# Attention with the maximum as the exponential's bias, copies on VectorE, and another order of work

**Profile.** One profiled execution on the slowest core, in us unless ns is written; L12 is line 12 of the kernel. 1 busy time (PEld: TensorE's weight loads), 2 busy tenths in 40 slices (PEclk: granted clock), 3 DMA queues, 4 the chain that ended last, 5 costly groups with the idle time before them and its releaser, 6 DMA issues.

```text
span 413.8 us, 9606 instructions
## 1 busy us (share of the span) xinstructions
PE 354.6 (86%) x3339; PEld 304.9 (74%) x3339; DVE 289.2 (70%) x536; ACT 203.1 (49%) x490; POOL 107.1 (26%) x174
## 2 busy tenths in 40 slices
PE   4969889999999999999987412999999999999992
PEld 2647667777767777767664311999999999999992
DVE  1955678887777777777666580487878787787881
ACT  1552155555555454555544210465756566565650
POOL 4531422221111111111000032023332524233312
PEclk9999899999999999999996555999999999999998
DMA  6382179800000000000000309756565756564100
GB/s 172 107 252 72 44 245 350 270 17 31 12 18 18 23 23 23 23 23 23 23 25 23 126 15 375 268 188 223 196 239 180 257 160 254 177 242 139 64 2 0
DMA packets 24998, 50.89 MB, mean 123 GB/s; under 512 B 2206, under 2 KB 15239, under 8 KB 24847
## 3 DMA queue, kind: packets, MB, share of 16 engines
q1 hardware_dynamic: 21351, 42.15, 31.1%
q0 software_dynamic: 2816, 7.64, 5.4%
q10 hardware_dynamic: 808, 0.79, 0.7%
HBM read 44.37 MB, written 7.21 MB: 125 GB/s over the span
## 4 chain that ended last, share of the span: by engine, by line
PE 67%; ACT 12%; DVE 9%; DMA 6%; issue 3%; SPq 1%; POOL 1%; DVEq 0%; ACTq 0%; POOLq 0%
PE bank L1012 18%; PE bank L1025 14%; PE bank L831 7%; ACT w_ring L668 6%; PE bank L950 4%; PE bank L898 4%; PE bank L916 3%; PE bank L837 3%; ACT w_ring L674 3%; DMA work<-token_rows,from_row 3%; PE bank L957 3%; PE bank L908 2%; PE bank L770 2%; PE bank L876 2%; DMA experts<-in_x_dram 2%
## 5 line engine op out<-in xcount | busy, mean ns | idle before, releaser
L1012 PE MATMUL bank<-work,w_ring 128*128 128x128 f32 x704 | 83.1, 277 | 0.0
L1012 PEld LDWEIGHTS bank<-work,w_ring 128*128 128x128 f32 x704 | 81.7, 194 | 0.0
L716 ACT ACTIVATE w_up<-experts 128x1024 fp32r x42 | 42.1, 1049 | 48.6 <-PE bank L1025 39.6
L728 ACT ACTIVATE work<-bank,b1T 128x128 f32<-128x128 f32 x176 | 49.9, 365 | 25.3 <-PE bank L1012 25.3
L674 ACT ACTIVATE w_ring<-w_ring 114x456 f32<-114x456 f32 x64 | 37.2, 581 | 47.1 <-DVE w_ring L1201 47.0
L1348 DVE TENSOR_TENSOR w_low<-experts,w_up 128x1024 fp32r<-128x1024 f32 x42 | 49.4, 1218 | 0.6 <-issue 0.6
L1025 PE MATMUL bank<-w_up,act_up 128*128 128x256 f32 x168 | 49.2, 293 | 0.0
L876 PE MATMUL bank<-ident,w_ring 114*114 114x114 f32 x256 | 36.1, 274 | 14.3 <-ACT w_ring L674 14.2
L554 POOL DMA_INDIRECT work<-token_rows,from_row x22 | 23.2, 1055 | 95.0 <-DVE work L1361 90.7
L1025 PE MATMUL bank<-w_up,act_low 128*128 128x256 f32 x168 | 47.4, 282 | 0.0
L1025 PE MATMUL bank<-w_low,act_up 128*128 128x256 f32 x168 | 47.4, 282 | 0.0
(11 more groups left out here) (162 smaller groups left out, 597.6 us busy)
## 6 DMA issues: line engine op xcount, KB each, us to landing
w_ring<-in_L_ffn_w_dram SPq DMA_DIRECT2D x22, 1024.0 KB, 5.0
experts<-in_L_ffn_w_dram SPq DMA_DIRECT2D x8, 1024.0 KB, 12.3
token_rows<-work SPq DMA_DIRECT2D x16, 228.0 KB
experts<-in_x_dram SPq DMA_DIRECT2D x3, 576.0 KB, 7.1
rows_room<-in_txt_dram SPq DMA_DIRECT2D x1, 1232.0 KB
attn_w<-in_L_ffn_b_dram SPq DMA_DIRECT2D x1, 1024.0 KB, 6.3
experts<-in_L_tok_W_proj_dram ACTq DMA_DIRECT2D x2, 384.0 KB, 4.0
experts<-in_L_attn_w_attn_dram SPq DMA_DIRECT2D x1, 768.0 KB, 7.2
```

The lines of the kernel that those rows point to most:

```text
L716: act.activation(w2_up[:, part, :], w2_sb[:, bass.ds(e, 1), part, :], ACT.Copy)\
L728: ins = act.activation(actT[:, par, c, :], bank[2 * par + c // 4][:, c % 4 * 128:(c % 4 + 1) * 128], ACT.Gelu, bias=b1T[:, bass.ds(e * FC ...
L1012: ins = pe.matmul(bank[2 * par + n][:, j * 128:(j + 1) * 128], w1_now[:, slot, c, f * 128:(f + 1) * 128], blkT[:, par, c, :], start=(c == ...
```

**Old kernel.**

| what | us |
|---|---|
| time, median of 3 (lowest to highest) | 417.17 (416.95 to 418.1) |
| profiled execution, its time / its span | 415.67 / 413.8 |
| busy over the span: TensorE, VectorE, ScalarE, GpSimd | 354.6, 289.2, 203.1, 107.1 |
| 100.6 to 212.0, ten steps of attention: TensorE, VectorE, ScalarE busy | 101.8, 80.4, 59.3 |
| 212.0 to 240.0, last step and router: TensorE, VectorE, ScalarE busy | 17.3, 17.4, 8.7 |
| mean granted clock of TensorE | 0.946 |

**Computes.**

```python
def _layernorm(x): ...                       # over the 256 channels, eps 1e-5
# x: (16, 3, 96, 96) images, txt: (16, 77, 256)
h = patch_embedding(x)                       # 16x16 patches -> LN(768) -> @ W_proj + b -> LN(256), cls, + pos: 37 rows
h = jnp.concatenate([h, txt], axis=1)        # (16, 114, 256)
...
# attention on _layernorm(h), 16 heads of 16 channels
qkv = jnp.einsum('btc,oc->bto', x, w_attn)
attn = jnp.einsum('bhqd,bhkd->bhqk', q, k) * DK ** (-0.5)
attn = jnp.where(mask, -jnp.inf, attn)       # causal
attn = jax.nn.softmax(attn, axis=-1)
out = jnp.einsum('bhqk,bhkd->bhqd', attn, v)
h = h + jnp.einsum('btc,oc->bto', out, w_proj)
...
# mixture of 8 experts on _layernorm(h), the best one for each token
expert_idx = argmax(softmax(x_flat @ gate_w)); expert_w = its probability
h = h + expert_w * (gelu(x_flat @ w1[e] + b1[e], exact) @ w2[e] + b2[e])
```

**Patch.** The diff does the following.

- In attention, VectorE no longer subtracts the maximum from the scores. It scales the maximum by -1/4 into a small tile (`shift_of`), and ScalarE reads the scores from PSUM with one exponential for each head, sixteen a step, with that tile's column as the bias.
- The copies of the transposed probabilities go from ScalarE to VectorE, spread between the residual, the statistics and the normalisation for the router; the fourth stands behind the normalisation.
- VectorE takes the maximum of the first group ahead of the output's multiplication. TensorE transposes the router's input behind the scores, does the projection ahead of the logits, transposes the first group of probabilities ahead of the value projection, and the next input ahead of the second group. The logits and the transposed input have other places in PSUM.
- In the patch stage TensorE's last transposes stand ahead of the second patch matmul, loads for the second norm and of the attention weights are queued at other points, and the first two images' statistics are separate groups.
- At the end of attention the early ranks stand behind the last logits on TensorE, and VectorE chooses the experts of the first fifteen images after the last normalisation.

```diff
@@ -66,7 +66,7 @@
     HALF = B // 2
     TILES = G
     WP = G // 2
-    PROJ, LOGITS = EC * T, EC * T + E
+    PROJ, LOGITS = EC * T, 2 * EC * T
     token_rows = nc.dram_tensor("token_rows", [B * T, 2 * E], F32)
     patch_rows = nc.dram_tensor("patch_rows", [G, R, E], F32)
@@ -180,6 +180,7 @@
         mv2 = sb("mv2", [T, 2, 2])
         rs2 = sb("rs2", [T, 2, 2])
         smax = sb("smax", [T, PAIRS, HG])
+        shift = sb("shift", [T, PAIRS, HG])
         logits = sb("logits", [T, B, X])
         lmax = sb("lmax", [T, B])
         lexp = sb("lexp", [T, B, X])
@@ -329,10 +330,9 @@
-        LN1_EARLY, PEELED = 2, 4
-        later = -(-(B - 2 * LN1_EARLY) // PEELED)
-        LN1_GROUPS = [range(2 * n, 2 * n + 2) for n in range(LN1_EARLY)] + \
-            [range(n, min(n + later, B)) for n in range(2 * LN1_EARLY, B, later)]
+        LN1_EARLY, PEELED = 3, 4
+        later = -(-(B - 4) // PEELED)
+        LN1_GROUPS = [range(0, 1), range(1, 2), range(2, 4)] + [range(n, min(n + later, B)) for n in range(4, B, later)]
         PATCH_LOADS = 16 * (PC // C)
         Z_LOADS = 16 * 5
@@ -372,7 +372,7 @@
             xv = x.rearrange("b c (h p) w -> c b h (p w)", p=PS)
             for c in range(C):
                 sp.dma_start(px[:, c, :], xv[c]).then_inc(ld_x[c], 16)
-            sp.wait_ge(ld_patch, PATCH_LOADS)
+            sp.wait_ge(ld_x[C - 1], 16)
             for dst, vec in ((b_patch_bc, b_patch), (ln2_g_bc, ln2_g), (ln2_b_bc, ln2_b)):
                 sp.dma_start(dst, vec.partition_broadcast(R)).then_inc(ld_z, 16)
             pos_v = pos_emb[0:1, 1:1 + G * G, :].rearrange("a (h u v) e -> v a h u e", u=WP, v=2)
@@ -380,6 +380,8 @@
             for v in range(2):
                 sp.dma_start(pos_bc[v * half:(v + 1) * half, :, :], pos_v[v].to_broadcast([HALF, G, WP, E]))\
                   .then_inc(ld_z, 16)
+            sp.wait_ge(ld_patch, PATCH_LOADS)
+            sp.wait_ge(ld_z, Z_LOADS)
             sp.dma_start(w_nat[:, 0:3 * EC, :], w_attn.rearrange("(m p) e -> p m e", p=128)).then_inc(ld_nat, 16)
             sp.dma_start(w_nat[:, 3 * EC:, :], w_proj.rearrange("(m p) e -> p m e", p=128)).then_inc(ld_nat, 16)
             sp.dma_start(cls_pos[:, 0, :], cls_token[0]).then_inc(ld_cls, 16)
@@ -527,10 +529,12 @@
                 pool.tensor_tensor(xn[:, par, :], xn[:, par, :],
                                    rs1[:, n, 0:1].to_broadcast([T, E]), ALU.mult).then_inc(xn_ready, 1)
-            for n in range(LN1_EARLY):
-                ln1_rstd(n)
-                tile_rstd(TILES - 2 + n)
-            pool.wait_ge(xn_ready, LN1_EARLY)
+            ln1_rstd(0)
+            ln1_rstd(1)
+            tile_rstd(TILES - 2)
+            ln1_rstd(2)
+            tile_rstd(TILES - 1)
+            pool.wait_ge(xn_ready, 2)
             def attention(s, par):
                 ahead, b = entry(s + 2), entry(s - 1)
@@ -628,7 +632,7 @@
                 act.wait_ge(xnT_ps, n + 1)
                 if not early(n, 2):
                     act.wait_ge(v_ps, n - 1)
-                act.activation(xnT[:, par, :, :], OX[:, 0:EC * T].rearrange("p (k t) -> p k t", k=EC),
+                act.activation(xnT[:, par, :, :], V[:, E:E + EC * T].rearrange("p (k t) -> p k t", k=EC),
                                ACT.Copy).then_inc(xnT_copied, 1)
             def copy_q(n):
@@ -643,8 +647,10 @@
                 act.activation(k_pair[:, :, v, :], A[:, EC * T:2 * EC * T].rearrange("p (c t) -> p c t", c=EC),
                                ACT.Identity, scale=in_pair[:, v:v + 1]).then_inc(k_copied, 1)
-            def copy_v(n, par):
+            def copy_v(n, par, more=True):
                 act.wait_ge(v_ps, n + 1)
+                if more:
+                    act.wait_ge(xnT_ps, n + 2)
                 if not early(n, 2):
                     act.wait_ge(pv_ps, n - 1)
                 act.activation(v_pad[:, par, :, 0:4:3, :],
@@ -661,18 +667,14 @@
             def attention(s, par):
                 f, n, m, r = entry(s), entry(s + 1), entry(s + 2), entry(s - 2)
-                def copy_pT(g):
-                    act.wait_ge(pT_ps, NG * f + g + 1)
-                    if g == 0 and not early(f, 1):
-                        act.wait_ge(pv_ps, f)
-                    act.activation(probsT[:, g, :, :, :],
-                                   bank[2 + g][0:T, 0:HG * T].rearrange("p (c v t) -> p c v t", c=EC, v=2),
-                                   ACT.Copy).then_inc(pT_copied, 1)
                 def exponentiate(g):
                     act.wait_ge(shifted, NG * f + g + 1)
-                    act.activation(probs[:, g, :, :], probs[:, g, :, :], ACT.Exp, scale=float(DK) ** -0.5)\
-                       .then_inc(exp_done, 1)
+                    if g == 0 and not early(f, 1):
+                        act.wait_ge(pT_ps, NG * f)
+                    for h in range(HG):
+                        ins = act.activation(probs[:, g, h, :], bank[2 + g][0:T, h * T:(h + 1) * T], ACT.Exp,
+                                             bias=shift[:, g, h:h + 1], scale=float(DK) ** -0.5)
+                    ins.then_inc(exp_done, 1)
                 if r is not None:
                     act.wait_ge(x2T_ps, r + 1)
@@ -681,22 +683,15 @@
                     act.activation(x2T[:, :, :], A[:, 0:EC * T].rearrange("p (k t) -> p k t", k=EC),
                                    ACT.Copy).then_inc(x2T_copied, 1)
                 if f is not None:
-                    exponentiate(0)
-                    exponentiate(1)
-                    copy_pT(0)
-                    exponentiate(2)
-                    copy_pT(1)
-                    exponentiate(3)
-                    copy_pT(2)
-                if m is not None:
-                    copy_xnT(m, par)
-                if f is not None:
-                    copy_pT(3)
+                    for g in range(NG):
+                        exponentiate(g)
                 if n is not None:
                     copy_q(n)
                     copy_k(n, 0)
                     copy_k(n, 1)
-                    copy_v(n, 1 - par)
+                    copy_v(n, 1 - par, more=m is not None)
+                if m is not None:
+                    copy_xnT(m, par)
             attention_steps(act, attention)
@@ -799,8 +794,8 @@
             patch_mm(0)
             patch_T(3)
             patch_T(4)
+            patch_T(5)
             patch_mm(1)
-            patch_T(5)
             patch_mm(2)
             pe.wait_ge(pg_ready, 1)
             weight_T(0)
@@ -820,7 +815,7 @@
             def norm_T(n, par):
                 pe.wait_ge(xn_ready, n + 1)
                 for k in range(EC):
-                    ins = pe.transpose(OX[:, k * T:(k + 1) * T], xn[:, par, k * 128:(k + 1) * 128],
+                    ins = pe.transpose(V[:, E + k * T:E + (k + 1) * T], xn[:, par, k * 128:(k + 1) * 128],
                                        ident[0:T, 0:T])
                 ins.then_inc(xnT_ps, 1)
@@ -876,18 +871,17 @@
                         ins = pe.transpose(bank[2 + g][0:T, i * T:(i + 1) * T], probs[:, g, i, :], ident[0:T, 0:T])
                     ins.then_inc(pT_ps, 1)
-                def next_mask(g):
-                    pe.wait_ge(pT_copied, NG * f + g + 1)
-                    mask(g)
-                if r is not None:
-                    if f is not None:
-                        pe.wait_ge(k_copied, 2 * f + 2)
+                def normed_T(r, par):
                     pe.wait_ge(x2n_ready, r + 1)
                     for k in range(EC):
                         ins = pe.transpose(A[:, k * T:(k + 1) * T], x2[:, par, k * 128:(k + 1) * 128],
                                            ident[0:T, 0:T])
                     ins.then_inc(x2T_ps, 1)
+                def next_mask(g):
+                    pe.wait_ge(pT_copied, NG * f + g + 1)
+                    mask(g)
                 if f is not None:
                     pe.wait_ge(q_copied, f + 1)
@@ -900,37 +894,37 @@
                                             start=False, stop=(c == EC - 1))
                             if c == EC - 1:
                                 ins.then_inc(scores_ps, 1)
-                if r is not None:
-                    pe.wait_ge(x2T_copied, r + 1)
-                    if b is not None:
-                        pe.wait_ge(o_done, b + 1)
-                    for k in range(EC):
-                        ins = pe.matmul(O[0:T, LOGITS:LOGITS + X], x2T[:, k, :], gate_sb[:, k, :],
-                                        start=(k == 0), stop=(k == EC - 1))
-                    ins.then_inc(logit_ps, 1)
+                if r is not None and f is not None:
+                    normed_T(r, par)
                 if b is not None:
                     pe.wait_ge(o_done, b + 1)
-                    if f is None:
-                        pe.wait_ge(logit_kept, r + 1)
                     for k in range(EC):
                         ins = pe.matmul(O[0:T, PROJ:PROJ + E], oT[:, k, :], w_projT[:, k, :],
```

(95 more changed lines are left out.)

**Estimate beforehand.** The prediction took VectorE's order of work in the attention step to bind. From 417 us it added 15 for fifteen longer steps and took off 3 outside the loop: 429 us, 80% range 410 to 440.

**Effect.** Change in run time: +5.1%.

The changed kernel takes 438.67 us (median of 4; 437.32 to 440.28) where the kernel before takes 417.4 beside it: ratio 1.0509, 95% interval 1.0465 to 1.0554. It is slower by 21 us, inside the predicted range and further out than the predicted 429.

The account below looks back on a forecast made before the run.

Parts of the forecast that it names:

- The serial chain behind the second transpose: Attention step: copy 1, logits and aggregation, GpSimd's root, normalisation, copy 3 in series; row sums at 124.4 instead of 123.45, +1.0 us.
- The maximum ahead of the product: Attention step, VectorE: the maximum ahead of the output's multiplication holds the projection back by some 0.4 us.
- The exponentials do not bind: Attention step, ScalarE: sixteen exponentials, at most 0.37 us each, need under 6 us and run beneath the projections.
- +15 over the fifteen steps that have all parts: Attention loop: each step 1.0 us longer, so 15 us more over fifteen steps.
- Outside the loop: Savings of 3 us: patch eviction hidden (-1.3), a first norm alone (-0.5), early ranks behind the last logits (-1).
- The way to the other side: Attention: GpSimd wait overlaps, VectorE never ends last, TensorE's 10.2 us a step binds, about 404 us; chance of faster 0.18.

**Why the prediction was right in direction and 10 us short.**

**Main cause.** The changed kernel is slower because VectorE, which now copies the transposed probabilities, makes the fourth copy only behind the router's normalisation, and that waits for GpSimd's reciprocal root. The row sums of every step wait for this copy. With the fourth copy moved ahead of the normalisation and nothing else touched, the kernel took 417.05 us beside 418.12 for the kernel before; the changed kernel had taken 438.67 beside 417.4. The regular period between row sums fell from 12.29 to 11.18 us. A second delay lies in series on the same chain: the first maximum ahead of the output's multiplication, 0.85 us a step. With both delays taken out the step is 10.32 us, shorter than the 11.11 of the kernel before, so the rest of the change gains about 0.8 us a step and the two delays outweigh it. The Trainium skill says in "PSUM — Partial Sum Buffer", section "Engine vs sequencer instructions", that the queues of ScalarE, VectorE and GpSimd are strictly first in, first out. The trace agrees: the fourth group was transposed at 122.60, VectorE stood idle 0.41 us for GpSimd, and the copy began at 124.22.

**The serial chain behind the second transpose: right.** The prediction summed copy, logits and aggregation, GpSimd's root, normalisation and copy to a step 1.0 us longer. Measured are 1.18 us (12.29 against 11.11). Its start was put right too: the second transposes were to end near 121.3 on a scale on which the row sums start at 112.30; in the measured step they start at 112.58, and the copy that waits for the second transposes starts at 121.86, so 9.28 us behind the row sums where 9.0 had been put. The 0.28 is no more than what the maximum, in the next paragraph, was put too low by.

**The maximum ahead of the product: right in kind, half the size.** It was put at 0.4 us. With the product moved back in front and nothing else, the projection starts 0.8 us earlier, the period falls from 12.29 to 11.44 and the time to 426.05 us. The prediction gives no working for the 0.4. In the changed kernel's timeline VectorE waits 0.46 us for the scores, the maximum takes 0.63, and only then comes the product.

**The exponentials do not bind: right here, but it was no property of theirs.** Sixteen exponentials were put at under 6 us a step; they take 4.05. The Trainium skill gives in "ScalarE: Activation LUTs", section "What ACT_TABLE_LOAD costs", 280 ns plus 0.833 ns an element for an activation whose bias is a column, and an overlap of 93 ns between neighbours. By that page it would be 375 ns alone and 282 from start to start, an estimate; the trace has 404 and about 245 (four exponentials take 1.10 us, eight 2.08), and the measurement decides. But with the bias exponential alone put into the kernel before, the time was 457.06 us. There ScalarE's third and fourth groups stand behind copies that wait for TensorE, and by the timeline their longer time comes out on the step: 0.9 us from the scores to the next row sums. Another 1.6 us a step are TensorE at the lower clock behind the longer waits.

**What failed: "+15 over the fifteen steps that have all parts".** The sum took all steps to be alike, each 1.0 us longer. The fifteen periods grew by 25.4 us, and 14.2 of that lies in the first four. Two things had been left out. First, in four steps VectorE also does the first norm's statistics of three images. In the kernel before they ran beside ScalarE's tail; once VectorE ends last, their 1.3 us lie on the path. Second, behind the longer waits TensorE was granted 1.2 GHz instead of 2.4 in three steps: from the row sums to the router's transposes 4.57, 5.57 and 4.53 us where it is 3.01 at full clock, 5.6 us together. With the statistics moved to the end of the step the kernel took 428.49 us, almost the predicted 429: the first four periods fell from 58.07 to 47.83 us, the fifteen together were 15.1 us longer than before, as the sum had it, and of all the row sums only the last took longer than at the full clock (1.25 us for 0.98). So the term of the sum that failed is the one for the first four steps: about 4 us put, 14.2 measured. (The prediction calls ten steps of 111.4 us the attention loop; all fifteen periods take 165.4. The sum goes by fifteen, so nothing hangs on it.)

**Outside the loop: about right.** A saving of 3 us was expected. The first row sums came 2.8 us earlier, the stretch from the last row sums to the indices of the first gather was 1.4 us shorter, and the rest 0.7 us longer: 3.5 us saved. Single parts of these were not tested, so whether each was sized rightly stays open.

**The way to the other side: not impossible, only not this order.** The prediction named TensorE's busy time as the bound, about 404 us, if VectorE never ended last. With both of VectorE's orders turned (product first, fourth copy ahead of the normalisation) the kernel took 405.01 us with a period of 10.32. That it lies so near 404 is in part luck: by the prediction's own terms, 15 steps of 10.2 us instead of 11.15 and 3 us saved outside, it would be about 400.

**What to carry to other kernels.**

Before moving work to an engine with time to spare, write out its program in order and mark what another engine waits for: anything that waits on a third engine belongs behind those instructions. One copy behind such a wait cost 22 us here, and with it ahead of the wait the kernel took no longer than before the change. Once an engine ends last, its side work can come out on the time, also what only some steps have; so sum the odd steps apart from the regular ones. And a part that is harmless in one order (exponentials ahead of copies) can cost 36 us in another, so price it in the order it will stand in.

**What the runs showed of the hardware that was not expected.**

- **TensorE's clock fell behind longer waits.** With the bias exponential alone, the row sums of every step but the first took 1.75 us for 0.98 (granted clock 0.50 in the step looked at), 1.6 us a step; TensorE had been busy 2.36 of the 4.29 us before them. In a regular step of the changed kernel it had been busy 2.19 of 3.70 us and kept the full clock; in a long step 1.24 of 3.77 and lost it. With the first norm's statistics moved away, the waits shrank and the low stretches early in attention were gone. Behind such a wait TensorE took up to 2.6 us more, from the row sums to the router's transposes 5.57 us where it is 3.01.
- **Short activations overlap well.** Exponentials of 114x114 from PSUM show 404 ns each and follow one another every 245 ns or so; sixteen take 4.05 us.
- **A longer record was not a longer copy.** ScalarE's copy of q (128x228) shows 0.48 us in the changed kernel and 0.35 before, which looks as if VectorE's reads of PSUM slowed it. But it starts at 121.08, while the exponential ahead of it ends at 121.32; before, it overlapped its neighbour by 0.10 us. From the neighbour's end to its own it is 0.24 us in the changed kernel and 0.25 before, and the two copies of k behind it end 0.69 us later in both.
